# A graph kernel of two layers: two units per load, one swap piece per unit, three rows at the start

## What was changed

Phase 1 begins with rows 0, 1 and 2 side by side, so that one transfer fetches three units (12 KB per partition) of one k-tile, except for the first units; the order of the row and column chunks, and which accumulator each row uses, change with it. In phases 2 and 3 a transfer fetches two consecutive units. The pieces of phases 2 and 3 are issued one after each unit, not two, and the steps behind them come later by as many units. The first loads are reordered (features and single units alternate, small inputs later), and TensorE does 16 transposes before the first unit.

```diff
-    groups = [(1, (0, 1), J, False) for J in range(1, NC)] + [(1, (0,), 0, False)]
-    groups += [(1, (2,), 2, False), (1, (2,), 3, False), (1, (1,), 0, True)]
+    groups = [(1, (0, 1, 2), J, False) for J in X_ORDER[:-2]] + [(1, (0, 1), 1, False), (1, (0,), 0, False)]
+    groups += [(1, (3,), 3, False), (1, (3,), 4, False), (1, (1,), 0, True)]
+    groups += [(1, (3,), 5, False), (1, (3,), 6, False), (1, (2,), 0, True), (1, (2,), 1, True)]
+    groups += [(1, (3,), 7, False)] + [(1, (3,), J, True) for J in range(3)]
...
-                wide = len(rows) == 2 and (g, u) != (0, 0)
-                units.append(Unit(g, phase, I, J, u, dual, k + 1 if wide else 0))
+                if phase > 1:
+                    slots = 2 if u % 2 == 0 else 0
+                elif g == 0 and u < 2:
+                    slots = 1
+                else:
+                    slots = len(rows) if k == 0 else 0
+                units.append(Unit(g, phase, I, J, u, dual, slots))
...
-        KEEP, SIDE_SQUARE, SIDE_SWAP, FOLD = 14, 16, 24, 32
-        SQUARED, SWAPPED = 6, 14
-        SCALE_MSG, ADD = 22, {2: 20, 3: 25}
+        KEEP, SIDE_SQUARE, SIDE_SWAP, FOLD = 10, 12, 22, 30
+        SQUARED, SWAPPED = 6, 18
+        SCALE_MSG, ADD = 33, {2: 32, 3: 35}
...
             for n, unit in enumerate(units):
-                if unit.wide < 2:
+                if unit.slots:
...
-                    sp.dma_start(raw[:, at:at + slots * CHUNK],
-                                 matrix[unit.chunk, unit.u, :, cols:cols + slots * CHUNK]
-                                 ).then_inc(raw_loaded[n % RAW_RING], 16)
-                if n == 1:
-                    load_x(1, 1)
+                    into = raw[:, at:at + slots * CHUNK]
+                    if unit.phase == 1:
+                        source = matrix[unit.chunk, unit.u, :, cols:cols + slots * CHUNK]
+                    else:
+                        into = into.rearrange("p (u n) -> p u n", u=slots)
+                        source = matrix[unit.chunk, unit.u:unit.u + slots, :, cols:cols + CHUNK
+                                        ].rearrange("u p n -> p u n")
+                    sp.dma_start(into, source).then_inc(raw_loaded[n % RAW_RING], 16)
+                if n in (0, 2):
+                    load_x(X_ORDER[0], n // 2)
...
-                for after in range(PIECES // PIECES_A_UNIT):
-                    pieces = range(after * PIECES_A_UNIT, (after + 1) * PIECES_A_UNIT)
-                    I = due(1, n, SIDE_SWAP + after)
+                for k in range(PIECES):
+                    I = due(1, n, SIDE_SWAP + k // 2)
...
-                    c = due(3, n, SWAPPED + after)
+                    c = due(3, n, SWAPPED + k)
                     if c is not None:
-                        if after == 0:
+                        if k == 0:
                             sp.wait_ge(squared, norm_no(3, c) + 1)
-                        for k in pieces:
-                            into, source = piece(msgs[c % 2], squares[norm_no(3, c) % 2], k)
-                            sp.dma_start(into, source).then_inc(swapped[norm_no(3, c) % 2], 16)
+                        into, source = piece(msgs[c % 2], squares[norm_no(3, c) % 2], k)
+                        sp.dma_start(into, source).then_inc(swapped[norm_no(3, c) % 2], 16)
...
+            for t in range(WARM_UP):
+                at = t % UNITS * P
+                pe.transpose(flat(3)[:, at:at + P], ident[:, :], ident[:, :])
```

More of the change, by code:

```diff
@@ L43 @@
 W_AHEAD = 2
+WARM_UP = 16
 LASTING_AHEAD = 1
-Unit = namedtuple("Unit", "group phase row chunk u dual wide")
+X_ORDER = (2, 3, 4, 5, 6, 7, 1, 0)
+Unit = namedtuple("Unit", "group phase row chunk u dual slots")
 def schedule(NC):
-    groups = [(1, (0, 1), J, False) for J in range(1, NC)] + [(1, (0,), 0, False)]
-    groups += [(1, (2,), 2, False), (1, (2,), 3, False), (1, (1,), 0, True)]
[L55 to L62, removed]
+    groups = [(1, (0, 1, 2), J, False) for J in X_ORDER[:-2]] + [(1, (0, 1), 1, False), (1, (0,), 0, False)]
+    groups += [(1, (3,), 3, False), (1, (3,), 4, False), (1, (1,), 0, True)]
+    groups += [(1, (3,), 5, False), (1, (3,), 6, False), (1, (2,), 0, True), (1, (2,), 1, True)]
+    groups += [(1, (3,), 7, False)] + [(1, (3,), J, True) for J in range(3)]
+    for I in range(4, NC - 1):
+        singles, duals = list(range(I + 1, NC)), list(range(I))
+        groups.append((1, (I,), I, False))
         while singles or duals:
@@ L153, in build @@
     for n, unit in enumerate(units):
-        if unit.wide == 2:
+        if not unit.slots:
             loads_of.append(loads_of[-1])
@@ L216, in by_tile @@
             return acc[q][:, :, :].rearrange("p h (t f) -> p (h t) f", f=P)
-        ACC = {2: (0, 1, 2, 3, 2, 1, 3, 2), 3: (0, 1, 3, 2, 0, 1, 3, 2)}
+        ACC = {1: (0, 2, 1, 3, 1, 3, 1, 3), 2: (1, 2, 3, 0, 3, 2, 0, 3), 3: (1, 2, 0, 3, 1, 2, 0, 3)}
+        SIDE = (None, 0, 2, 0, 2, 0, 2, 0)
         SUMMED_FOR = {(2, 4): 3, (2, 5): 2, (2, 6): 4, (2, 7): 5, (3, 0): 1, (3, 1): 6, (3, 2): 7, (3, 3): 8}
         def main_of(phase, I):
-            if phase == 1:
-                return 1 if I == 2 else 2 * (I % 2)
             return ACC[phase][I]
         def side_of(I):
-            return 0 if I == 2 else 2 * (I % 2) + 1
+            return SIDE[I]
         def chunk_of(tensor, c):
@@ L332, in build @@
         ROUND, LOWER = NORM[2] + 3, NORM[2] + 4
-        STORE = NORM[3] + 13
-        PIECES_A_UNIT = 2
+        STORE = NORM[3] + 12
         X_AGAIN = begins[1, 3]
-        LAST_HALVES = ends[1, NC - 1] + 38
+        LAST_HALVES = ends[1, NC - 1] + 34
         lasting_before[LAST_HALVES] = LAST
@@ L365, in load_x, with store @@
                 sp.dma_start(by_row(feats, c)[:, tiles, :], x_chunks[c][:, tiles, :]).then_inc(x_loaded[c][h], 16)
-            load_x(1, 0)
+            def store(c):
+                sp.wait_ge(normed, norm_no(3, c) + 1)
+                sp.dma_start(out_chunks[c], rows_of(c)).then_inc(stored, 16)
             def piece(into, source, k):
@@ L374, in _ @@
             for n, unit in enumerate(units):
-                if unit.wide < 2:
+                if unit.slots:
                     matrix = A_units if unit.phase == 3 else AT_units
-                    slots = 2 if unit.wide else 1
+                    slots = unit.slots
                     at, cols = (n % RAW_RING) * CHUNK, unit.row * CHUNK
@@ L380, in _ @@
                         sp.wait_ge(unit_done, n + slots - RAW_RING)
-                    sp.dma_start(raw[:, at:at + slots * CHUNK],
-                                 matrix[unit.chunk, unit.u, :, cols:cols + slots * CHUNK]
-                                 ).then_inc(raw_loaded[n % RAW_RING], 16)
-                if n == 1:
-                    load_x(1, 1)
-                if unit.phase == 1 and unit.row == 0 and unit.u in (3, 5) and unit.chunk:
-                    load_x((unit.chunk + 1) % NC, unit.u // 5)
@@ L391, in _ @@
+                    sp.dma_start(into, source).then_inc(raw_loaded[n % RAW_RING], 16)
+                if n in (0, 2):
+                    load_x(X_ORDER[0], n // 2)
+                if unit.phase == 1 and unit.row == 0 and unit.u in (3, 5) and unit.chunk != X_ORDER[-1]:
+                    load_x(X_ORDER[X_ORDER.index(unit.chunk) + 1], unit.u // 5)
+                for k in range(PIECES):
+                    I = due(1, n, SIDE_SWAP + k // 2)
                     if I:
-                        if after == 0:
+                        if k == 0:
@@ L393, in _ @@
                             sp.wait_ge(side_squared, I)
-                        for k in pieces:
-                            into, source = piece(turn[:, :], chunk_of(below, I), k)
-                            sp.dma_start(into, source).then_inc(side_swapped, 16)
-                    I = due(2, n, SWAPPED + after)
+                        into, source = piece(turn[:, :], chunk_of(below, I), k)
+                        sp.dma_start(into, source).then_inc(side_swapped, 16)
+                    I = due(2, n, SWAPPED + k)
@@ L398, in _ @@
                     if I is not None:
-                        if after == 0:
+                        if k == 0:
                             sp.wait_ge(squared, norm_no(2, I) + 1)
-                        for k in pieces:
-                            into, source = piece(chunk_of(feats, I), squares[norm_no(2, I) % 2], k)
-                            sp.dma_start(into, source).then_inc(swapped[norm_no(2, I) % 2], 16)
-                    c = due(3, n, SWAPPED + after)
+                        into, source = piece(chunk_of(feats, I), squares[norm_no(2, I) % 2], k)
@@ L405, in _ @@
+                        sp.dma_start(into, source).then_inc(swapped[norm_no(2, I) % 2], 16)
+                    c = due(3, n, SWAPPED + k)
                     if c is not None:
-                        if after == 0:
+                        if k == 0:
                             sp.wait_ge(squared, norm_no(3, c) + 1)
```

(48 more changed lines are left out.)

## The computation

```python
# layer 0
xw    = x @ weight
scale = sum(d_list * filt * d_list, axis=0)
x     = layernorm(x + adj @ (scale[:, None] * (adj @ xw)) + bias)
# layer 1
inv_deg = 1 / adj.sum(axis=0)          # 0 where infinite
x     = layernorm(x + (adj.T @ x) * inv_deg[:, None])
```

## The kernel as it stood

| | |
|---|---|
| median of 3 runs | 2154.8 us |
| profiled execution, own time | 2154.43 us |
| span in the profile | 2152.6 us |
| TensorE matmul busy | 2122.9 us (99%) |
| VectorE busy | 1741.7 us (81%) |
| ScalarE busy | 1557.1 us (72%) |
| DMA | 710.35 MB, mean 330 GB/s |
| granted TensorE clock | 0.999 |

### Its profile

One profiled execution on the slowest core, in us unless ns is written; L12 is line 12 of the kernel. 1 busy time (PEld: TensorE's weight loads), 2 busy tenths in 40 slices (PEclk: granted clock), 3 DMA queues, 4 the chain that ended last, 5 costly groups with the idle time before them and its releaser, 6 DMA issues.

```text
span 2152.6 us, 26116 instructions
## 1 busy us (share of the span) xinstructions
PE 2122.9 (99%) x9352; PEld 1741.4 (81%) x9352; DVE 1741.7 (81%) x1805; ACT 1557.1 (72%) x2197; POOL 83.0 (4%) x24
## 2 busy tenths in 40 slices
PE   8999999999999999999999999999999999999998
PEld 6888888888888888888888778777787878888886
DVE  7988777867575756766668998999998888989987
ACT  7888676756564645656657796967987887887876
POOL 0000000000000000000000000000000020220202
PEclk9999999999999999999999999999999999999999
DMA  9999797887786776888779999999999999999996
GB/s 389 409 409 367 239 339 252 292 281 256 252 279 196 243 227 195 267 279 282 259 259 393 365 406 349 410 352 354 409 390 368 395 398 387 409 389 389 408 393 264
DMA packets 216434, 710.35 MB, mean 330 GB/s; under 512 B 26352, under 2 KB 55408, under 8 KB 209264
## 3 DMA queue, kind: packets, MB, share of 16 engines
q1 hardware_dynamic: 215728, 708.42, 90.8%
q10 hardware_dynamic: 576, 0.26, 0.0%
HBM read 692.85 MB, written 4.19 MB: 324 GB/s over the span
## 4 chain that ended last, share of the span: by engine, by line
PE 86%; DVE 4%; DMA 4%; ACT 3%; issue 2%; SPq 1%; POOLq 0%; POOL 0%; ACTq 0%; DVEq 0%
PE acc L820 85%; DVE raw_r L718 3%; DMA raw<-AT 2%; ACT hi L523 1%; DMA raw<-A 1%; ACT below L503 1%; PE acc L789 1%; DVE stats L628 1%; DMA feats<-w_lo 0%; ACT w_hi L497 0%; SPq L403 0%; SPq L381 0%; ACT feats_r L509 0%; DVE below L618 0%; DVE below L623 0%
## 5 line engine op out<-in xcount | busy, mean ns | idle before, releaser
L718 DVE TENSOR_TENSOR raw_r<-raw,hi 128x1024 fp32r<-128x1024 f32 x1312 | 1540.4, 1220 | 195.1 <-ACT hi L523 125.7
L523 ACT ACTIVATE hi<-raw 128x1024 fp32r<-128x1024 f32 x800 | 832.7, 1058 | 253.2 <-DMA raw<-A 133.0
L520 ACT ACTIVATE hi<-raw 128x1024 fp32r<-128x1024 f32 x512 | 535.4, 1049 | 60.8 <-DMA raw<-AT 38.7
L820 PE MATMUL acc<-raw_r,feats_r 128*128 128x512 f32 x1704 | 529.8, 392 | 11.1 <-DVE raw_r L718 10.7
L820 PE MATMUL acc<-hi,feats_r 128*128 128x512 f32 x1704 | 526.0, 390 | 2.0 <-ACT hi L523 2.0
L820 PE MATMUL acc<-hi,y_r 128*128 128x512 f32 x1704 | 525.0, 389 | 0.0
L820 PE MATMUL acc<-hi,w_hi_r 128*128 128x512 f32 x1360 | 393.4, 391 | 7.5 <-ACT hi L520 7.5
L820 PE MATMUL acc<-raw_r,w_hi_r 128*128 128x512 f32 x1360 | 392.9, 390 | 0.4 <-DVE raw_r L718 0.3
L820 PE MATMUL acc<-hi,w_lo_r 128*128 128x512 f32 x1360 | 392.4, 390 | 0.0
L820 PEld LDWEIGHTS acc<-raw_r,feats_r 128*128 128x128 f32 x1704 | 315.5, 188 | 92.7 <-DVE raw_r L718 30.3
L820 PEld LDWEIGHTS acc<-hi,feats_r 128*128 128x128 f32 x1704 | 319.3, 188 | 71.1 <-ACT hi L523 4.5
(11 more groups left out here) (67 smaller groups left out, 243.3 us busy)
## 6 DMA issues: line engine op xcount, KB each, us to landing
raw<-AT SPq DMA_DIRECT2D x690, 512.0 KB, 5.3
raw<-A SPq DMA_DIRECT2D x512, 512.0 KB, 7.5
raw<-AT SPq DMA_DIRECT2D x55, 1024.0 KB, 10.9
feats<-x SPq DMA_DIRECT2D x16, 256.0 KB, 11.1
turn<-below SPq DMA_DIRECT2D x112, 32.0 KB, 4.3
out<-below SPq DMA_DIRECT2D x7, 512.0 KB, 7.5
feats<-turn SPq DMA_DIRECT2D x64, 32.0 KB, 4.3
feats<-w_lo SPq DMA_DIRECT2D x64, 32.0 KB, 4.3
```

Source lines behind the costliest of these rows:

```text
L520: act.activation(slot(hi, n, HI_RING), slot(raw, n, RAW_RING), ACT.Copy, accum_out=deg_parts[:, unit.row, at:at + 1]).then_inc(hi_ready, 1)
L523: act.activation(slot(hi, n, HI_RING), slot(raw, n, RAW_RING), ACT.Copy).then_inc(hi_ready, 1)
L718: dve.tensor_tensor(slot(lo, n, RAW_RING), slot(raw, n, RAW_RING), slot(hi, n, HI_RING).bitcast(F32), ALU.subtract).then_inc(lo_ready, 1)
L820: done = pe.matmul(acc[into][:, h, :], w, tile[:, h * BANK:(h + 1) * BANK], start=start, stop=False, skip_group_check=True)
```

## Expected

TensorE was taken to bound most of the kernel, with SyncE's issuing the limit late while pieces go out. The forecast was 2154.8 - 27 (late stretches) - 3 (start), about 2125 us, between 2109 and 2146 us.

## On the chip

Run time stayed within half a per cent, up by 0.3%.

The changed kernel takes 2160.88 us (median of 8 runs, 2157.2 to 2165.68) against 2154.57 us before: a ratio of 1.003, 95% interval 1.002 to 1.0041. It is slower by some 6 us where 30 us less were forecast. The profiled execution took 2162.57 us, its span is 2160.8 us.

A forecast was written before the change was run, and what follows sets the result against it.

The forecast's parts named there:

- TensorE falls 191 matmuls, 42 us, short from 1200 to 2000 us.: 1200 to 2000 us: against 451 matmuls per 100 us, TensorE falls short by 54, 66, 46 and 25, worth 42 us.
- SyncE's issuing, 1.8 us a unit, is the limit while pieces go out.: Late in the kernel: two pieces take SyncE 1.14 us and the load 0.58 us, about 1.8 us against TensorE's 1.33 us.
- not 27: Late stretches: 27 us of the 42 us counted on, after about 7 us for VectorE and 8 us the ring doesn't cover.
- Where two rows end 8 units apart their pieces overlap, which the ring should bridge.: Rows ending 8 units apart: pieces still overlap, the ring should bridge it; some 8 us allowed for what it doesn't cover.
- Two pieces and one load for two units is one piece per unit.: While pieces go out: two units need one load and two pieces, about 1.8 us in place of 3.6, against TensorE's 2.67 us.
- VectorE comes next, at 97%.: 1400 to 1600 us: VectorE, busy 186.9 us for 836 matmuls, would need 202 us in 200 at the full rate.
- the 7 us that the prediction held back: 1400 to 1600 us: with VectorE at some 97%, about 7 us of the 42 us don't come back.
- The start returns 3 us.: First 20 us: of 11 us lost, an earlier first unit and a warm TensorE return perhaps 3 us; the stream of loads remains.
- The way to end slower, 2162 us: Slow stretches and each row: packets hold the engines, loads of two starve the ring, about 2162 us; chance of slower 0.05.

## Looking back

### Why the prediction was wrong

The main cause of the outcome: the change has SyncE issue the loads of two units and then the two pieces of those units in a row. It spreads the pieces, which is a gain, and then puts them back in twos behind a late load, which costs more. With the loads of one unit alone put back, and all else of the change kept, the kernel took 2140.6 us: 20 us less than the change and 13 us less than before. Waiting for two slots ahead of every second load took that kernel from 2140.6 to 2147.3 us; issuing both loads together and both pieces behind them, with the same waits, from 2147.3 to 2163.5 us; merging the two loads into one transfer, which is the change, ends at 2160.9 us. So the late load is 5 to 7 us, the order some 16 us, the size of the transfer nothing that shows. What the order does is shown in the stream: with the same waits the DMA moved 381 to 383 GB/s while a row's pieces went out one behind each load, and 355 to 358 GB/s with two behind two, while TensorE uses up 386 GB/s of loads.

Why two transfers are dear behind each other stays open. With the same 16 pieces in another order the changed kernel took 2146.8 us. But all of this came back ahead of 1800 us, where the pieces of most rows alternate with those of another row for 8 units, and there the new order makes neighbours read the same 32 partitions and write different ones. In the last rows, where a row's pieces go out alone and neighbours stopped reading the same partitions, TensorE started 1382 matmuls in 320 us against 1380. That shared reads are the price is therefore not shown, though the time came out as that theory had it.

How that reaches TensorE: the time from a unit's rounding on ScalarE to its first matmul, worked out from the starts in the trace as a mean over four rows of phase 3, is the stock that a row's own work can eat. Late in a row's pieces (units 28 to 31 of the next row) it is 3.4 us in the changed kernel, 3.4 us with the pieces in the other order, 4.2 us with two single loads behind the wait, 5.7 us with the wait alone and 6.0 us with one unit per load. Then ScalarE's scaling and VectorE's addition and statistics come, and TensorE loses about 2.3 us a row in the changed kernel and 0.2 us with one unit per load.

Now the steps of the prediction.

- *TensorE falls 191 matmuls, 42 us, short from 1200 to 2000 us.* Mis-sized. The full rate of 0.222 us was read from 451 matmuls in 100 us, and 16 of these are short ones, of 128 columns, that turn a row by the weight (L789). Without them it is 435 in 98.46 us, 0.226 us each, and the kernel before started 531 in 120 us from 2000 us on, where TensorE never waited: 0.226 us too. At that rate 3540 fit in 800 us, 3417 were there, and the shortfall is 123 matmuls, 28 us. The views, by line of the kernel before (us, then TensorE's busy time and matmuls, its weight loads, clock, DMA share, GB/s), first L820, the matmuls of 512 columns, then L789:

```profile
200.00:300.00 100.00, 98.46 (x435) 81.28 (x434) 1.00 0.80 260
200.00:300.00 100.00, 1.95 (x16) 1.94 (x16) 1.00 0.80 260
```

- *SyncE's issuing, 1.8 us a unit, is the limit while pieces go out.* Right as far as it goes, and only half of the matter. With the pieces spread and single loads the kernel took 13 us less, not 27. In the changed kernel SyncE waits for slots while one row's pieces go out, but the DMA moved 359 to 370 GB/s there, where it moves some 410 without pieces. The step that failed is that the stream would go on at its full rate once issuing let it: pieces slow it themselves, and how much depends on what stands next to them.
- *Where two rows end 8 units apart their pieces overlap, which the ring should bridge.* It doesn't. In the overlap SyncE takes 3.1 us for four pieces and a load, against 2.72 us of TensorE for the two units. With two pieces after each unit put back, which ends the overlap, the changed kernel took 2151.3 us, and 33 of the 43 matmuls that came back from 1200 to 2120 us lie ahead of 1600 us, among rows that end in twos.
- *Two pieces and one load for two units is one piece per unit.* Never weighed: the price was taken to be SyncE's time alone, and for that the order doesn't matter. It is 16 us.
- *VectorE comes next, at 97%.* Not what held the changed kernel: from 1400 to 1600 us VectorE was busy 187 us before and after. With single loads it was 192 us, 96%, while TensorE rose from 836 to 858 matmuls, still 27 short of the 885 that fit at 0.226 us. That is 6 us, near the 7 us that the prediction held back; whether VectorE is what holds them, no run shows.
- *The start returns 3 us.* It returned none: 5307 matmuls by 1200 us before, 5304 after without the 16 transposes. That the stream of loads sets that end, as the prediction said, was not tested by itself.
- *The way to end slower, 2162 us: packets hold the DMA engines, none of the 42 us comes back, and loads of two wait for a later slot and starve the ring at each row.* The total is close, 2160.9 us, and it was given a chance of 1 in 20; that the number fits is in part luck, since spreading the pieces with single loads gains 13 us, and the loads of two units then lose 20. The late load is measured, at 5 to 7 us. That the pieces slow the stream itself is right. That it is by their packets is not shown: with straight copies of 16 packets in place of pieces of 32 the kernel took 2165.1 us, but these lie on half as many partitions too.

The Trainium skill, "SBUF — State Buffer", section "Door 1: The DMA port swizzle", says that DMA bandwidth depends on how many SBUF ports the partitions reach, and that blocks 0 to 31 and 32 to 63 lie on the same ports, 64 to 95 on others. By that rule the new order changes little within a row, whose neighbours now read blocks 0 and 1 or 2 and 3, and the 1382 matmuls against 1380 in the last rows agree. Where two rows alternate, it lets neighbours write blocks on different ports in place of one block, and the 327 and 352 GB/s there agree; that they do so for this reason, no run shows.

### What to carry to other kernels

Two changes that each gain can lose together when they share a queue: write down the order in which the queue will see the transfers, and compare the interleaving, not only the counts. When the stock of a ring is what carries a pipeline over a periodic disturbance, measure it in the trace (from a tile's first use by the first engine to its use by the last) at its lowest point before taking slots away or making the disturbance denser. Before a count of matmuls serves as a full rate, see that all of them are of one size. And when a run gives the time that a theory forecast, look where in the kernel the gain lies before taking the theory as shown.

### What the runs showed of the hardware that was not expected

- The DMA share says little about the rate: it is 1.03 from 2000 to 2120 us at 401 GB/s before and at 388 GB/s after. Packets that are slowed count as busy: in the kernel before, a packet of 4 KB took 163 ns on average from 1992 to 2050 us, and 184 ns from 1973 to 1987 us, while pieces went out.
- Transfers of 32 KB between blocks of 32 partitions slow a stream of loads of about 410 GB/s to 374 to 383 GB/s in all when they alternate with the loads, and to 355 to 370 GB/s when two follow two. Half as many packets of twice the size, on 16 partitions, were no better.
- TensorE starts a matmul of 512 columns every 0.226 us whether units multiply their tile once or twice: 435 in 98.46 us in a stretch that has both kinds, and 531 in 120 us where each does so once.
